# A 16-image MetaFormer block pair: images kept in window order on the chip, the ungrouped image first, and the first pass's maxima added to the queries on VectorE

**Trace summary.** How to read it: one execution, slowest core, us unless ns; L and a number is a source line. 1 busy time by engine, 2 the same in 40 slices (tenths; PEclk the granted TensorE clock), 3 DMA queues, 4 the chain that set the end, 5 groups by cost and what they waited for, 6 DMA issues and landing times.

```text
span 1013.1 us, 27125 instructions
## 1 busy us (share of the span) xinstructions
PE 802.2 (79%) x11232; PEld 622.7 (61%) x11232; DVE 490.8 (48%) x1080; ACT 444.0 (44%) x690; POOL 354.3 (35%) x866
## 2 busy tenths in 40 slices
PE   3466776276828875897799898499999999999998
PEld 2345555164616753675777666377777787776766
DVE  3244454263428616674536733455664465465411
ACT  0233352152305431752585483145435444553573
POOL 3335445353424504631512221224423322331233
PEclk9999888597959996998899998799999899999999
DMA  7000000004003033510130400442144044404000
GB/s 218 23 2 4 3 3 7 20 2 103 6 20 85 21 80 90 126 44 19 40 69 6 102 4 25 114 103 68 41 105 106 13 95 106 99 22 91 6 6 12
DMA packets 23450, 53.45 MB, mean 53 GB/s; under 512 B 9552, under 2 KB 18080, under 8 KB 21280
## 3 DMA queue, kind: packets, MB, share of 16 engines
q1 hardware_dynamic: 22752, 51.47, 21.3%
q10 hardware_dynamic: 576, 0.25, 0.1%
HBM read 45.40 MB, written 6.30 MB: 51 GB/s over the span
## 4 chain that ended last, share of the span: by engine, by line
PE 38%; DMA 7%; issue 4%; DVE 4%; SPq 3%; POOL 3%; ACT 2%; POOLq 0%; ACTq 0%; DVEq 0%
PE ps L1214 35%; DMA hx<-hat_scratch 5%; SPq L473 3%; PE ps L1221 1%; DVE nmx L936 1%; DMA hat_scratch<-hat 1%; ACT prob L1169 1%; DVE hat L917 0%; DVE hat L916 0%; DMA x_all<-x_scratch 0%; ACT L1169 0%; PE ps L1476 0%; PE ps L1270 0%; PE ps L1506 0%; ACT L1196 0%
## 5 line engine op out<-in xcount | busy, mean ns | idle before, releaser
L936 DVE TENSOR_REDUCE nmx<-ps 128x4 f32<-128x1024 f32 x96 | 114.4, 1220 | 50.2 <-PE ps L1214 49.8
L1196 ACT ACTIVATE hidden<-ps 128x512 f32<-128x512 f32 x96 | 57.2, 597 | 142.2 <-PE ps L1214 141.9
L1214 PE MATMUL ps<-turned_x,we 128*128 128x256 f32 x384 | 104.6, 397 | 0.0
L1214 PE MATMUL ps<-we,hidden 128*128 128x96 f32 x768 | 103.4, 287 | 0.7 <-ACT hidden L1196 0.7
L1214 PEld LDWEIGHTS ps<-we,hidden 128*128 128x128 f32 x768 | 96.9, 200 | 11.0 <-issue 7.1
L1169 ACT ACTIVATE prob<-ps 128x1024 f32<-128x1024 f32 x96 | 93.5, 1025 | 16.3 <-PE ps L1214 15.4
L545 POOL TENSOR_SCALAR veps_c<-mv_c 128x2 f32<-128x2 f32 x32 | 9.3, 290 | 235.5 <-DVE mv_c L711 235.2
L1214 PEld LDWEIGHTS ps<-turned_x,we 128*128 128x128 f32 x384 | 67.4, 194 | 17.0 <-issue 7.6
L1214 PE MATMUL ps<-wconv,xpp 128*128 128x96 f32 x576 | 71.6, 286 | 4.2 <-POOL xpp L631 3.7
L1214 PE MATMUL ps<-u_turned 32*64 32x64 f32 x3072 | 52.9, 238 | 27.1 <-DVE nmx L936 17.7
L1214 PEld LDWEIGHTS ps<-wconv,xpp 128*128 128x128 f32 x576 | 69.8, 202 | 7.1 <-POOL xpp L631 4.1
(11 more groups left out here) (230 smaller groups left out, 1616.4 us busy)
## 6 DMA issues: line engine op xcount, KB each, us to landing
hx<-hat_scratch SPq DMA_DIRECT2D x16, 1536.0 KB, 12.7
hy<-hat_scratch SPq DMA_DIRECT2D x16, 768.0 KB, 5.9
hat_scratch<-hat SPq DMA_DIRECT2D x32, 96.0 KB, 1.9
x_scratch<-x_all SPq DMA_DIRECT2D x128, 6.0 KB
x_all<-in_x SPq DMA_DIRECT2D x4, 384.0 KB, 4.3
x_all<-x_scratch SPq DMA_DIRECT2D x16, 96.0 KB, 1.9
out<-u_hid SPq DMA_DIRECT2D x16, 96.0 KB, 1.7
x_scratch<-x_all SPq DMA_DIRECT2D x64, 12.0 KB
```

The source lines that it names most:

```text
L936: v.tensor_reduce(dst, src, AX.X, ALU.max, negate=True).then_inc(sem("c_mx"), 1)
L1196: a.activation(hidden[:, 2 * k:2 * k + 2, :].rearrange("p m n -> p (m n)"), ps[:, k % 2, :], ACT.Gelu).then_inc(sem("c_h"), 1)
L1214: return m.matmul(o, l, r, start=start, stop=stop)
```

**Timings so far.**

| what | value |
|---|---|
| time, median of 3 | 1014.95 us (1008.29 to 1016.97) |
| profiled execution: time, span | 1014.97 us, 1013.1 us |
| PE busy | 802.2 us (79%) |
| DVE, ACT, POOL busy | 490.8, 444.0, 354.3 us |
| mean granted TensorE clock | 0.925 |
| 1024-wide VectorE reduction out of PSUM (nmx) | 1.220 us, x96 |
| transpose of stk against ident | x192, 33.6 us busy |
| hx<-hat_scratch, issue to landing | 12.7 us, 1536 KB, x16 |
| hy<-hat_scratch, issue to landing | 5.9 us, 768 KB, x16 |
| x_all<-x_scratch, issue to landing | 1.9 us, 96 KB, x16 |

**Computes.**

```python
def reference(x, ...):                      # x: (16, 16, 16, 96), f32
    x = x + _L0_conv_ref(_ln_c(x), ...)     # shifted-window attention
    t = _to_tokens(x)
    t = t + _L0_ffn_ref(_ln_t(t), ...)      # binarized FFN, quantized by groups of images
    x = _from_tokens(t, x)
    x = x + _L1_conv_ref(_ln_c(x), ...)     # deformable attention
    t = _to_tokens(x)
    t = t + _L1_ffn_ref(_ln_t(t), ...)      # 4 experts, the best 2 of each token
    return _from_tokens(t, x)

# _L0_conv_ref: image shifted by (4, 4), windows of 8 x 8, 12 heads of 8; cosine scores times a scale,
#   plus 16*sigmoid(bias) and a mask of -100 across the seams; softmax; projection; shift back
# _L0_ffn_ref, _quantize_activations_groupwise (the last n % 5 images stay zero):
for g in range(NUM_GROUPS):                 # NUM_GROUPS = 5, so gs = 3 and image 15 is in no group
    ag = x[g * gs:(g + 1) * gs]
    gamma = jnp.max(jnp.abs(ag))
    xq = xq.at[g * gs:(g + 1) * gs].set(jnp.clip(ag * QB / (gamma + EPS), -QB + EPS, QB - EPS))
# _L1_conv_ref: q = x @ w_q + b_q; 3x3 grouped convolution of q, layer norm, gelu, offsets = tanh(...)*8;
xs = _bilinear_sample_zero(xg, warp)        # weights are the "hats" max(0, 1 - |distance|) in y and x
attn = softmax(q k^T / sqrt(8)); y = (attn v) @ w_o + b_o
```

**Patch.**

- The window order changes from 4-column strips to plain rows of a window, and images stay in it through the second pass: `leave` and `back` and the DRAM copy are gone, and the host puts the output rows in place. `c_xt` transposes a second time, straight into PSUM by image row, and four ScalarE copies (`c_xp`) put the shifted quarters into the convolution's planes.
- The hats in x now go by image column of a tile: two transfers of 768 KB, each line 6 KB, in place of one of 1536 KB with lines of 12 KB.
- The host puts image 15, in no group, first; groups are images 1 to 15 of the new order.
- The negative maxima land in contraction rows 13 to 15 of each head slot, where the keys have a one for their own head; VectorE adds them to the transposed queries (`a_nmt`), and the `pick` matmuls and ScalarE's copy `nmt` are gone.
- Weights load in other groups, the set-up pieces stand at other places, and all five tables of orders are new.

```diff
+FIRST = IMAGES - QIMG
...
+TOP = HD + MASKROWS
...
-a_nm 21.66 40.77 57.46 74.15 90.84 112.38 129.65 151.83 172.01 195.23 218.16 245.33 287.83 330.47 367.88 421.40
-c_xt 135.59 171.40 215.72 216.77 268.75 332.25 376.82 439.45 483.82 516.55 533.17 566.78 600.39 634.00 667.61 701.03
-c_st 129.66 130.72 134.48 201.49 203.18 206.34 273.66 281.20 307.62 343.06 381.42 449.23 486.10 524.62 558.66 592.27
+a_nm 22.96 42.09 67.10 87.87 108.82 131.53 159.52 182.03 213.04 242.56 268.22 305.25 333.23 372.44 447.90 477.92
+c_xt 47.07 164.14 187.71 192.21 287.34 376.15 426.63 479.67 524.14 562.26 614.41 633.57 675.25 710.06 746.31 786.14
+c_st 37.81 155.19 156.65 161.79 271.43 274.23 277.79 350.59 352.05 379.70 459.23 487.15 526.01 610.95 615.97 642.13
...
-leave 123.80 124.85 127.32 195.63 197.32 199.15 265.19 267.02 268.71 335.50 337.25 339.02 480.24 482.54 483.82 486.06
-back 127.16 128.21 130.68 198.99 200.68 202.51 268.55 270.38 272.07 338.86 340.61 342.38 483.60 485.90 487.18 489.42
-hout 164.82 225.76 264.79 276.91 298.12 381.62 438.32 498.46 523.61 557.25 590.86 624.47 658.08 690.63 724.05 757.47
-hin 167.28 228.22 267.82 291.58 312.63 384.08 440.78 500.92 526.07 559.71 593.32 626.93 660.54 693.09 726.51 759.93
+hout 72.43 187.99 218.67 296.35 315.05 427.91 457.57 517.67 549.39 596.37 639.03 670.12 713.48 755.10 782.37 823.37
+hin 75.99 191.55 222.23 299.91 322.43 431.47 461.13 521.23 552.95 599.93 642.59 673.68 717.04 758.66 785.93 826.93
...
-        pick = sb("pick", [P, HG, WIN])
-        nmt = sb("nmt", [P, TILES, P])
-        hx = sb("hx", [P, TILES * DG * TOK])
+        hx = sb("hx", [P, TILES, DG * TOK])
-        ebraw = hx[0:WIN, 0:HEADS * 8 * 15].rearrange("p (h n) -> p h n", h=HEADS)
+        ebraw = hy[0:WIN, 0:HEADS * 8 * 15].rearrange("p (h n) -> p h n", h=HEADS)
+        cxt = sb("cxt", [P, TOK])
...
-            for n, (_, name, i) in enumerate(turns(plan)):
-                for f in set_up.get(n, ()):
+            for _, name, i in turns(plan):
+                for f in set_up.get((name, i), ()):
                     f()
                 pieces[name](i)
 
         def fed(i):
-            return i < QIMG
+            return i >= FIRST
+
+        def group(i):
+            return (i - FIRST) // GIMG
 
         def ends(i):
-            return i < QIMG and i % GIMG == GIMG - 1
+            return fed(i) and (i - FIRST) % GIMG == GIMG - 1
...
-        L2 = ["table", "cpb_w1", "cpb_b1", "cpb_w2", "flip", "pick", "wproj"]
+        L2 = ["table", "cpb_w1", "cpb_b1", "cpb_w2", "flip", "wproj"]
         L3 = ["w1", "w1s", "w2", "b2"]
-        L4 = ["wqs", "wqt", "wconv", "lng", "lnb", "woffp", "posc", "wks", "wv", "wo", "wg", "we1", "we2", "be2", "tri"]
+        LW = ["wqt", "wconv", "be2"]
+        L4 = ["wqs", "lng", "lnb", "woffp", "posc", "wks", "wv"]
+        L5 = ["wo", "wg", "we1", "we2", "tri"]
...
-            def leave(i):
-                w("b_x2" if fed(i) else "a_x1", i)
-                image = x2_dram[TOK * i:TOK * i + TOK, :].rearrange("(r c) k -> r c k", c=SIDE)
-                for t in range(TILES):
-                    for b in range(4):
-                        c0 = (SHIFT + 4 * b) % SIDE
-                        r0 = (SHIFT + 8 * t) % SIDE
-                        for h in range(1 if t == 0 else 2):
-                            rows = 8 if t == 0 else 4
-                            a0 = (r0 + 4 * h) % SIDE
-                            p0 = 32 * b + 16 * h
-                            sp.dma_start(image[a0:a0 + rows, c0:c0 + 4, :], x_all[p0:p0 + 4 * rows, i, t, :]).then_inc(landed("x2_out", i), 16)
-
-            def back(i):
-                sp.wait_ge(*at("x2_out", i))
-                w("x_back", i - 1)
-                sp.dma_start(x_all[:, i], x2_dram[TOK * i:TOK * i + TOK, :].rearrange("(p t) k -> p t k", t=TILES)).then_inc(sem("x_back"), 16)
...
-                yrow = bass.AP(d.tensor, d[0].offset, [[DG * TOK, SIDE], [0, 8], [1, DG * TOK]])
-                xrow = bass.AP(d.tensor, d[1].offset, [[0, SIDE], [2 * DG * TOK, 8], [1, 2 * DG * TOK]])
-                sp.dma_start(hy[:], yrow).then_inc(landed("hat_in", i), 16)
-                sp.dma_start(hx[:], xrow).then_inc(landed("hat_in", i), 16)
+                line = DG * TOK
+                rows = bass.AP(d.tensor, d[0].offset, [[line, SIDE], [0, 8], [1, line]])
+                sp.dma_start(hy[:], rows).then_inc(landed("hat_in", i), 16)
+                for t in range(TILES):
+                    cols = bass.AP(d.tensor, d[1].offset + 8 * t * line, [[0, SIDE], [line, 8], [1, line]])
+                    sp.dma_start(hx[:, t, :], cols).then_inc(landed("hat_in", i), 16)
...
+            keys = stk[:, :, 1].rearrange("p t (g s n) -> p t g s n", g=HG, n=SW)
+            for h in range(HG):
+                own.mark(g.memset(keys[:, :, h, :, TOP + h], 1.0))
...
-                    dst = nst[:, t, :].rearrange("p (s n) -> p s n", n=SW)[:, :, 0:HG]
+                    dst = nst[:, t, :].rearrange("p (s n) -> p s n", n=SW)[:, :, TOP:TOP + HG]
                     src = ps[:, 4:8, HG * WIN * t:HG * WIN * (t + 1)].rearrange("p s (g n) -> p s g n", n=WIN)
                     v.tensor_reduce(dst, src, AX.X, ALU.max, negate=True).then_inc(sem("a_mx"), 1)
+
+            def a_nmt(i):
+                dve.wait_ge(*at("a_nm", i))
+                most = bass.AP(ps[:].tensor, ps[:, 3, 0:TOK].offset, [ps[:].ap[0], [P, TILES], [0, HG], [1, P]])
+                queries = aqt.rearrange("p t (g n) -> p t g n", g=HG)
+                v.tensor_tensor(queries, queries, most, ALU.add).then_inc(sem("a_nmt"), 1)
...
-                dve.wait_ge(*at("x_back", i))
+                w("b_x2" if fed(i) else "a_x1", i)
...
-            def a_nmt(i):
-                act.wait_ge(*at("a_nm", i))
-                w("a_st", i - 1)
-                a.copy(nmt[:].rearrange("p t n -> p (t n)"), ps[:, 3, 0:TOK]).then_inc(sem("a_nmt"), 1)
...
-                w("c_q", i - 2)
+                w("c_q", i - 1)
+                a.copy(cxt[:], ps[:, 2, 0:TOK]).then_inc(sem("c_xnt"), 1)
+
+            def c_xp(i):
+                act.wait_ge(*at("c_xt", i))
                 w("c_conv", i - 2)
-                a.copy(xpp[:, i % 2, 1:3, 8:8 + P], ps[:, 2, 0:TOK].rearrange("p (a n) -> p a n", a=2)).then_inc(sem("c_xnt"), 1)
+                half, low = SIDE // 2, SHIFT // 2
+                turned_rows = ps[:, 2, TOK:2 * TOK].rearrange("p (r n a) -> p a r n", a=2, n=half)
+                planes = xpp[:, i % 2, 1:3, 8:8 + P].rearrange("p a (r n) -> p a r n", n=half)
+                for r0, r1, rt in ((0, SIDE - SHIFT, SHIFT), (SIDE - SHIFT, SIDE, 0)):
+                    for n0, n1, nt_ in ((0, half - low, low), (half - low, half, 0)):
+                        a.copy(planes[:, :, rt:rt + r1 - r0, nt_:nt_ + n1 - n0], turned_rows[:, :, r0:r1, n0:n1]).then_inc(sem("c_xp"), 1)
...
-                    for ch in range(2):
-                        src = ebraw[:, 6 * b:6 * b + 6, :].rearrange("p h (r c) -> p h r c", c=15)[:, :, :, 4 * ch:4 * ch + 4]
-                        for h in range(6):
-                            ins = mm(ps[:, 6 + b, WIN * h + 32 * ch:WIN * h + 32 * ch + 32], flip[:], src[:, h])
+                    src = ebraw[:, 6 * b:6 * b + 6, :].rearrange("p h (r c) -> p h r c", c=15)[:, :, :, 0:8]
+                    for h in range(6):
+                        ins = mm(ps[:, 6 + b, cols(h, WIN)], flip[:], src[:, h])
...
-            def window_scores(g, t, lhs, rhs, start):
+            def window_scores(g, t, lhs, rhs):
                 for k in range(2):
                     for s in range(SLOTS):
                         r = slice(SW * s, SW * s + SW)
                         from_ = P * g + WIN * k
                         ins = mm(ps[WIN * k:WIN * k + WIN, 4 + s, cols(HG * t + g, WIN)],
-                                 lhs[r, t, from_:from_ + WIN], rhs[r, t, from_:from_ + WIN], start, t == TILES - 1 or start)
+                                 lhs[r, t, from_:from_ + WIN], rhs[r, t, from_:from_ + WIN])
                 return ins
 
             def a_s(i, g):
                 if g == 0:
                     pe.wait_ge(*at("a_kt", i))
                     pe.wait_ge(*at("a_qt", i))
+                    if i == 0:
+                        pe.wait_ge(sem("bias_tanh"), 4)
                     banks.take([4, 5, 6, 7], "a_mx", i)
                 for t in range(TILES):
-                    ins = window_scores(g, t, aqt, akt, True)
+                    ins = window_scores(g, t, aqt, akt)
                 if g == HG - 1:
                     ins.then_inc(sem("a_s"), 1)
 
@@ -1306,16 +1318,9 @@
             def a_stt(i, g):
                 if g == 0:
                     pe.wait_ge(*at("a_nmt", i))
-                    if i == 0:
-                        pe.wait_ge(sem("bias_tanh"), 4)
                     banks.take([4, 5, 6, 7], "a_exp", i)
-                for k in range(2):
-                    for s in range(SLOTS):
-                        r = slice(SW * s, SW * s + SW)
```

(156 more changed lines are left out.)

284 lines of the change are left out of this document (123 added, 161 removed).

**Outcome.** Faster: a run takes 8.0% less time than it did.

The changed kernel takes 932.14 us (median of 4, 930.57 to 938.28) against 1015.15 us before: a ratio of 0.9205, 95% interval 0.9146 to 0.9264, so faster by 83 us.

A forecast was written before the change was run, and what follows sets the result against it. TensorE was taken to bound the kernel from about 700 us, with idle waits for DRAM before 400 us. 1015 less 55 (trip and ungrouped image), 7 (matmuls net) and 8 (clock) gave 945 us, range 908 to 985.

The forecast's parts named there:

- Where the kernel is bound: From about 700 us TensorE bounds, busy 97 of 100 us; between 100 and 400 us it idles 42, 39 and 26 us.
- The size of the trip: Second passes waiting for images through DRAM: 50 to 60 us of VectorE's 83 us return, the ungrouped image's work included.
- a group's second passes start some 20 us earlier: Sync queue: dropping 36 copies a group, some 21 us of issues, lets second passes begin some 20 us sooner.
- The ungrouped image first: Early in the kernel: the new tables give TensorE second-pass work from about 50 us, not 167.
- The pick matmuls: TensorE: 768 matmuls vanish, about 13 us by 3072 score matmuls busy 52.9 us; a ScalarE copy of 0.37 us an image goes.
- What was put against it: VectorE addition about 0.9 us a first pass, second transposes 6 us in all, four small ScalarE copies; net perhaps 7 us less.
- The hat transfers: DMA of the hats: same bytes in lines half as long, expected to take about the same 12.7 us.
- The clock: TensorE's clock of 0.79: a denser TensorE may win back some of it, 5 to 10 us.
- The other side: Rival on in-order engines: second-pass pieces ahead of first-pass pieces delay groups, ending at 1030 us; slower was given 0.03.

**Why the prediction was right in time and side, and where its terms were off.**

**The main cause** is the way of the images through DRAM: in the old kernel each left in 12 copies and came back in one before its second pass. With this trip alone taken out of the old kernel, the time fell from 1013.55 to 936.71 us, 77 us of a total gain of 83 us. Within it, it was the issues: in the new kernel, a trip with 12 copies an image cost 49 us (981.22 us), and one with the same bytes in a single copy 7 us (939.34 us), which is not clear of noise. Before, the sync queue issued 24 copies in a row in 16.23 us before the first image of a group came back, and VectorE, whose table had the statistics next, stood still with first-pass work behind them.

**Time and side.** The prediction said 945 us, 908 to 985. Measured were 932.14 us. That it came so near is in part luck: the trip was put some 20 us too low, while some 8 us for the clock and the gain of the new order, which were counted in, were not seen.

**Where the kernel is bound.** It said that TensorE bounds the part from about 700 us on and that the gain lies before 400 us. From 700 to 800 us TensorE is busy 97 of 100 us before and after; from 100 to 400 us the idle time fell from 106 to 52 us, 54 of the 76 us of idle time that went. This held, but another 13 us lie from 600 to 700 us, where the old kernel still issued copies until 633.4 us.

**The size of the trip.** It counted 50 to 60 us for the trip and the ungrouped image together, of the 83.3 us that VectorE's statistics had stood, since the last group would keep its own chain and other waits would take over. This step is the one that was mis-sized: the trip alone gave 77 us. Neither reason held in the main. With the trip alone out, TensorE's idle time fell by 69 us, beside those 83.3 us of waiting, and the stretch of the last group, 600 to 700 us, went from 83 to 99 us busy. Another 8 us came as less busy time with the very same matmuls, at a mean clock of 0.953 instead of 0.925. The step that a group's second passes start some 20 us earlier was too high for the first group: its statistics began at 175.7 us instead of 185.3 us.

**The ungrouped image first.** It said that second-pass work from about 50 us would fill TensorE. The work came (the first statistics of a second pass are at 54.5 us instead of 185.3 us), but as a gain it isn't seen without the trip: everything else in the change makes the difference between 936.71 and 932.14 us, with ratio intervals that overlap (0.9199 to 0.9272, 0.9146 to 0.9264). With the old maxima by pick matmuls in both and the trip in neither, the new order took 950.07 us and the old one 936.71 us, so there it cost 13 us (the new tables were made for a kernel without these matmuls). Where the trip was kept, the rest of the change was worth 32 us (1013.55 to 981.22 us). But there the 192 copies held the queue for 96 us instead of 125 us. An estimate: 42 us were won where the single copy an image cut those 96 us to 12 us, half a microsecond for each, so the 29 us are worth some 14 us; and the pick matmuls are out as well. What is left for the order is not shown. The order by itself, with all else old, wasn't run.

**The pick matmuls.** It priced the matmuls that add the negative maxima by their number, 768 beside 3072 score matmuls busy 52.9 us, at 13 us. The kernel before has a row for them:

```profile
L1214 PE MATMUL ps<-nmt,pick 32*64 32x128 f32 x768 | 26.2, 288 | 7.3 <-ACT nmt L1085 4.0 <-issue 2.0 <-DVE nmx L936 1.2
```

They were busy 26.2 us, 34 ns each, against 17 ns for a score matmul: 128 columns of output were busy twice as long as 64. With them back the changed kernel took 950.07 us, some 15 to 18 us more; its busy time was 19 us longer and its idle time the same. But in the old order without the trip, taking them out gave nothing (936.71 and 938.52 us). So taking them out paid only with the new tables; why not with the old ones stays open. The old tables were made with the matmuls in place, and VectorE's addition of 0.947 us stands in the chain of a first pass there; that this is the reason is not shown.

**What was put against it.** VectorE's addition was put at 0.9 us and takes 0.947 us. The second transposes were put at 6 us of busy time and have 6.4 us; left out with three of the four small copies, the kernel took 932.62 us, so they cost nothing that can be seen. The hat transfers (interpolation weights, spread over the partitions through DRAM) were to stay as they were: in halves, each lands in 10.7 us (median) instead of 12.7 us for the whole, and VectorE waited 3.1 us for them instead of 27.8 us. With the trip alone out of the old kernel it waited 15.6 us, and with the trip put back into the new one 2.8 us. What the halves and what the tables did to this wait was not isolated.

**The clock.** A denser TensorE was to win back 5 to 10 us. The mean clock rose from 0.925 to 0.936 and the stretch from 200 to 300 us from 0.84 to 0.93, but from 100 to 200 us it is 0.81 after 0.79, although TensorE is busy 75 us there instead of 58, and from 50 to 100 us it fell from 0.96 to 0.81 with TensorE busy 34 us instead of 32. The busy time fell by only 6.6 us although 26 us of pick matmuls went and only 6.4 us of transposes came. So a gain of 5 to 10 us isn't seen in the changed kernel, but neither can these 13 us be read as a loss: groups of matmuls overlap, and three profiles of the very same matmuls (the changed kernel, and the trip put back in one and in 12 copies) have 795.6, 790.8 and 807.4 us of busy time. The 7.7 us less busy time of the old kernel without the trip are within that spread too.

**The other side.** The prediction's strongest rival was that the new tables, with second-pass pieces ahead of first-pass pieces on in-order engines, would turn the gain into other waits, 1030 us. With the trip back in the new tables it was 981 us, and without it 932 us: this did not happen to that size. A part of it may have: with the pick matmuls in place, the new order was the 13 us slower that are named above.

**What to carry to other kernels.**

Count the issues of a queue, not only the bytes: 12 small DMAs an image in a queue that also serves others cost 42 us that a single DMA of the same bytes did not. When a wait of an in-order engine stands before work of other stages, it can come back nearly whole when it goes: here TensorE idled 69 us less for 83.3 us of waiting, and the kernel gained 77 us. Test a new order apart from the wait that it comes with: here it gave nothing that can be seen once the wait had gone. Price a kind of matmul by its own row and not by its share of the count, and test its removal in the order that will be kept: the same 26 us of matmuls were worth 15 to 18 us in one order and nothing in the other.

**What the runs showed of the hardware.**

An issue of a copy of 6 or 12 KB held the sync queue for 0.586 us in the median (0.582 at the least) when it wrote image rows in DRAM in pieces of 4 columns, and for 0.421 us (median) when it wrote the same bytes as lines of 384 bytes, 768 bytes apart; an issue of 96 KB in one piece took 0.344 us. So more bytes did not make an issue longer. Between the first two the copies differ only in their destination, but the kernels around them differ as well, so that the destination sets the time is not isolated. The median time to landing was 1.5 us for the 6 and 12 KB copies of the second kind and 1.8 us for 96 KB; for the first kind no trace has it.

The clock granted to TensorE does not follow its busy share alone: 0.81 at 75 us busy of 100 (after, 100 to 200 us), and 0.84 at 61 us busy of 100 (before, 200 to 300 us). Executions of one kernel differ as well: the changed kernel with one pair of transposes took 940.0 us at a mean clock of 0.927 and 926.7 us at 0.946. The mean clock does not settle the time either: the changed kernel took 932.08 us at 0.936 and 932.20 us at 0.956. So a difference of 5 us between two kernels of this kind can't be read from single executions.
